# Causal attention: the mask moves from TensorE matmuls to VectorE's maxima and a GpSimd cut

### What is the reference?

```python
qkv = (xn @ qkv_w + qkv_b).reshape(b, s, 3, H, HD)        # s = 1024, H = 16 heads, HD = 8
scores = jnp.einsum('bhqd,bhkd->bhqk', q, k) / np.sqrt(HD)
causal = jnp.triu(jnp.ones((s, s), dtype=bool), 1)
scores = jnp.where(causal[None, None], -jnp.inf, scores)
attn_w = jax.nn.softmax(scores, axis=-1)
attn = jnp.einsum('bhqk,bhkd->bhqd', attn_w, v)
```

### What does the change do?

The mask matmuls of both passes are gone, and with them the loads of the identity and mask tiles at the start. In the first pass the maxima of blocks that contain the diagonal (32 of 48 a group) are taken by `tensor_tensor_reduce`: it adds a tile LATER (0, and -1e30 for later keys), writes the bf16 sum to a scratch tile, and returns the maximum. The scratch tiles alternate, and a wait on an earlier maximum keeps their writes in order. In the second pass GpSimd zeroes the later keys' exponentials of each diagonal block, 128x256 elements for a pair of heads, between ScalarE's exponential and the values matmuls, which now wait for a new semaphore `cut`. GpSimd's split of the next group's maxima stands between the two halves of its cuts.

```diff
@@ pe_max
-                                          KP[p][rows, pr, half * CH:half * CH + width], start=True, stop=not diag)
-                if diag:
-                    for part in range(2):
-                        for par in range(2):
-                            rows = slice(RT * par, RT * par + RT)
-                            at = width - P + 64 * part
-                            mm = nc.tensor.matmul(dst2[par][:, at:width], w["ident_h"][rows, part, :], w["mask_qk_h"][rows, part, 64 * part:P],
-                                                  start=False, stop=part == 1)
+                                          KP[p][rows, pr, half * CH:half * CH + width], start=True, stop=True)
@@ pe_scores
-                    if diag:
-                        for part in range(2):
-                            for par in range(2):
-                                rows = slice(RT * par, RT * par + RT)
-                                cols = P if part else 64
-                                mm = nc.tensor.matmul(SB[pr][:, par, off:off + cols], w["ident_h"][rows, part, :],
-                                                      w["mask_kq_h"][rows, part, 0:cols], start=False, stop=part == 1)
@@ pe_values
-                pe.wait_ge(sems["exp_done"], gi * NEX + ex_at[n] + 2)
+                if s2[n][3]:
+                    pe.wait_ge(sems["cut"], gi * NCUT + 2 * diags.index(n) + 2)
+                else:
+                    pe.wait_ge(sems["exp_done"], gi * NEX + ex_at[n] + 2)
@@ dve_max
-                    nc.vector.tensor_reduce(dst, SA[bank_at(gi, i, par) % 3][:, 0:width], AX.X,
-                                            ALU.max).then_inc(sems["scores1_read"], 1)
+                    src = SA[bank_at(gi, i, par) % 3][:, 0:width]
+                    if diag:
+                        if gi * NU + 2 * i + par - 1 > 0:
+                            dve.wait_ge(sems["scores1_read"], gi * NU + 2 * i + par - 1)
+                        nc.vector.tensor_tensor_reduce(out=SUMS[par][:, 0:width], in0=src, in1=LATER[:, CH - width:CH], scale=1.0,
+                                                       scalar=-3.0e38, op0=ALU.add, op1=ALU.max,
+                                                       accum_out=dst).then_inc(sems["scores1_read"], 1)
+                    else:
+                        nc.vector.tensor_reduce(dst, src, AX.X, ALU.max).then_inc(sems["scores1_read"], 1)
@@ new
+            def pool_cut(pool, gi, part):
+                for n in diags[part * len(diags) // 2:(part + 1) * len(diags) // 2]:
+                    off = s2[n][2]
+                    for pr in range(2):
+                        pool.wait_ge(sems["exp_done"], gi * NEX + ex_at[n] + pr + 1)
+                        block = EB[slot_at[n]][pr][:, :, off:off + P]
+                        nc.gpsimd.affine_select(out=block, in_=block, pattern=[[0, 2], [1, P]], compare_op=ALU.is_ge, fill=0.0,
+                                                base=0, channel_multiplier=-1).then_inc(sems["cut"], 1)
@@ run_attention, gpsimd
+                    t["pool_split"](pool, 0, 0, 0)
                     for g in range(GROUPS):
-                        t["pool_split"](pool, g, g % NB, 0)
                         if 0 < g <= GROUPS - NB:
                             pool.wait_ge(sems["pv_done"], g * NQ)
                             pool_v(pool, g + NB - 1, (g - 1) % NB)
                         if t["UNITS"] == 2:
                             t["pool_split"](pool, g, g % NB, 1)
+                        t["pool_cut"](pool, g, 0)
+                        if g + 1 < GROUPS and t["UNITS"] == 1:
+                            t["pool_split"](pool, g + 1, (g + 1) % NB, 0)
+                        t["pool_cut"](pool, g, 1)
+                        if g + 1 < GROUPS and t["UNITS"] == 2:
+                            t["pool_split"](pool, g + 1, (g + 1) % NB, 0)
@@ start
-                for name, of in halves:
-                    for r in (0, RT):
-                        src = a[of].rearrange("(h i) n -> i h n", h=2)
-                        sp.dma_start(w[name][r:r + RT, :, :], src).then_inc(s_halves, 16)
-                sp.wait_ge(s_halves, 16 * 2 * len(halves))
```

More of the change, by code:

```diff
@@ L103, in build @@
         early = ("cols", "qkv_w", "v_bias", "ident", "mean_w", "centre_w", "head_sel", "head_back")
-        halves = (("ident_h", "ident_b"), ("mask_qk_h", "mask_qk"), ("mask_kq_h", "mask_kq"))
         for name, shape, dt in (
@@ L113, in build @@
                 ("head_sel", [P, H], F32), ("head_back", [H, P], F32), ("sim_sum", [H, P], F32), ("iota", [P, CH // P, E], F32),
-                ("ident_h", [P, 2, P], BF16), ("mask_qk_h", [P, 2, P], BF16), ("mask_kq_h", [P, 2, P], BF16),
                 ("exp_sel", [E, E, P], BF16), ("bc_sel", [6 * DS, 2 * DS, P], BF16)):
@@ L280, in build @@
         ZEROS = work[:, 19, :]
+        LATER = work[:, 20, 0:CH]
+        SUMS = [work[:, 20, CH + i * CH // 2:CH + (i + 1) * CH // 2].bitcast(BF16) for i in range(2)]
         SA = [ps[:, i, :] for i in range(3)]
@@ L327, in attention @@
             NQ = len(s2)
+            diags = [n for n, u in enumerate(s2) if u[3]]
+            NCUT = 2 * len(diags)
             lastk = [max(u[1] for u in s2 if u[0] == qh) for qh in range(2)]
@@ L394, in attention @@
                 "scores1", "x_half", "scores1_read", "m_ready", "m_turned", "m_read", "m_chain", "m_part",
-                "v_ready", "scores2", "exp_done", "pv_done", "o_sb")}
+                "v_ready", "scores2", "exp_done", "cut", "pv_done", "o_sb")}
             loaded = [sem(f"{tag}_loaded{p}") for p in range(NB)]
@@ L516, in pe_scores @@
                         mm = nc.tensor.matmul(SB[pr][:, par, off:CH], KP[p][rows, pr, kc * P:(kc + 1) * P],
-                                              q_cols(p, 2 * pr + par, qh * CH + off, CH - off)[rows, :], start=True, stop=not diag)
-                    if diag:
-                        for part in range(2):
-                            for par in range(2):
-                                rows = slice(RT * par, RT * par + RT)
-                                cols = P if part else 64
-                                mm = nc.tensor.matmul(SB[pr][:, par, off:off + cols], w["ident_h"][rows, part, :],
-                                                      w["mask_kq_h"][rows, part, 0:cols], start=False, stop=part == 1)
+                                              q_cols(p, 2 * pr + par, qh * CH + off, CH - off)[rows, :], start=True, stop=True)
                     mm.then_inc(sems["scores2"], 1)
@@ L597, in dve_max @@
                 dve.wait_ge(sems["scores1"], gi * NP1 + i + 1)
-                pr, qt, half, width, _ = s1[i]
+                pr, qt, half, width, diag = s1[i]
                 unit, at = part_of(i)
@@ L651, in run_attention @@
             ahead = [min(2, GROUPS - 1 - g) for g in range(GROUPS)]
-            v_init, s_w2 = sem(f"{tag}_v_init"), sem(f"{tag}_w")
+            v_init, s_w2, s_later = sem(f"{tag}_v_init"), sem(f"{tag}_w"), sem(f"{tag}_later")
             s_init = [sem(f"{tag}_init{p}") for p in range(NB)]
@@ L702, in _ @@
                     nc.vector.memset(KP[0], 1.0).then_inc(s_init[0], 1)
+                    if causal:
+                        dve.wait_ge(s_later, 2)
                     for i in range(LEAD):
@@ L715, in _ @@
                 def _(pool):
+                    if causal:
+                        pool.memset(LATER, 0.0).then_inc(s_later, 1)
+                        pool.wait_ge(s_later, 1)
+                        diagonal = LATER[:, CH - P:CH].rearrange("p (a n) -> p a n", a=1)
+                        nc.gpsimd.affine_select(out=diagonal, in_=diagonal, pattern=[[0, 1], [-1, P]], compare_op=ALU.is_ge, fill=NEG,
+                                                base=0, channel_multiplier=1).then_inc(s_later, 1)
                     for p in range(1, NB):
@@ L732, in _ @@
                             t["pool_split"](pool, g, g % NB, 1)
-        s_w, s_halves, s_zero = sem("s_w"), sem("s_halves"), sem("s_zero")
+                        t["pool_cut"](pool, g, 0)
[4 more added lines that the diff above has]
+                            t["pool_split"](pool, g + 1, (g + 1) % NB, 0)
+        s_w, s_zero = sem("s_w"), sem("s_zero")
         s_gate, s_rows0 = [sem(f"s_gate{i}") for i in range(8)], sem("s_rows0")
```

### Where does the old version spend its time?

The page is one execution under the profiler, slowest core; times in us unless marked ns, Lnnn a source line. Parts: engine busy times, 40 slices in busy tenths (PEclk is TensorE's granted clock), DMA queues, the critical chain, the costliest instruction groups (busy, mean ns, idle before and its releaser), DMA issues. The chain is left out here.

```text
span 2688.1 us, 37988 instructions
## 1 busy us (share of the span) xinstructions
PE 2128.1 (79%) x13727; PEld 803.0 (30%) x13727; DVE 1868.3 (70%) x3014; ACT 1491.8 (55%) x2121; POOL 653.8 (24%) x889
## 2 busy tenths in 40 slices
PE   4489999987989565588778876773899999999974
PEld 2233333332434365123223322221122222222212
DVE  3478888853554343277777777782899999999943
ACT  4336666664555343245445544542377777777774
POOL 0100000000000245365666566662000000000000
PEclk9679999998999777699889989985699999999996
DMA  4531111103000022012122212221011101010003
GB/s 125 152 117 52 44 63 44 50 32 105 1 0 0 17 60 56 25 56 66 56 71 71 67 53 70 75 70 48 26 32 34 39 27 39 27 39 27 27 20 94
DMA packets 126770, 139.63 MB, mean 52 GB/s; under 512 B 31160, under 2 KB 88344, under 8 KB 126240
## 3 DMA queue, kind: packets, MB, share of 16 engines
q1 hardware_dynamic: 124544, 133.10, 16.6%
q0 software_dynamic: 2048, 4.20, 0.5%
HBM read 82.81 MB, written 52.82 MB: 50 GB/s over the span
## 5 line engine op out<-in xcount | busy, mean ns | idle before, releaser
L607 DVE TENSOR_REDUCE m_cat<-ps 128x1 f32<-128x512 f32 (+3 forms) x1824 | 1041.2, 628 | 123.1 <-PE ps L486 72.5
L580 ACT ACTIVATE work<-ps 128x1024 f32<-128x1024 f32 (+3 forms) x896 | 785.3, 932 | 385.8 <-PE ps L516 223.2
L486 PE MATMUL ps<-work 50*128 50x512 bf16 (+3 forms) x1792 | 509.6, 375 | 139.4 <-DMA work<-scratch_q 58.7
L547 PE MATMUL ps<-work 128*32 128x512 f32 (+3 forms) x3584 | 440.5, 564 | 0.7 <-ACT work L580 0.5
L1884 POOL TENSOR_TENSOR work<-work 128x512 f32<-128x512 f32 x256 | 325.1, 1275 | 133.9 <-DVE work L1787 112.1
L486 PEld LDWEIGHTS ps<-work 50*128 50x128 bf16 x1792 | 133.7, 93 | 675.1 <-DVE m_cat L607 522.0
L1547 PE MATMUL ps<-work,w_ident 128*128 128x512 f32 x512 | 294.4, 693 | 49.7 <-POOL work L1884 48.9
L516 PE MATMUL ps<-work 53*128 53x512 bf16 (+3 forms) x1792 | 282.5, 358 | 21.6 <-ACT work L580 13.8
L1673 ACT ACTIVATE ps<-work,a_neg 128x512 f32<-128x512 f32 x256 | 175.9, 688 | 205.3 <-DVE work L1787 202.6
L1775 DVE TENSOR_TENSOR work<-work,ps 128x1024 f32<-128x1024 f32 x128 | 154.2, 1205 | 150.5 <-PE ps L1540 121.1
L628 POOL CAST m_parts<-m_neg 40x128 bf16<-40x128 f32 x48 | 13.7, 285 | 883.2 <-DVE m_neg L619 883.2
(11 more groups left out here) (293 smaller groups left out, 2550.1 us busy)
## 6 DMA issues: line engine op xcount, KB each, us to landing
work<-scratch_c SPq DMA_DIRECT2D x128, 256.0 KB, 3.2
scratch_o<-work SPq DMA_DIRECT2D x64, 256.0 KB, 2.3
work<-scratch_k SPq DMA_DIRECT2D x128, 100.0 KB
work<-scratch_q SPq DMA_DIRECT2D x128, 100.0 KB
scratch_q<-work SPq DMA_DIRECT2D x48, 128.0 KB, 2.4
scratch_k<-work SPq DMA_DIRECT2D x48, 128.0 KB, 2.4
scratch_q<-w_W SPq DMA_DIRECT2D x48, 128.0 KB, 2.8
scratch_k<-w_W SPq DMA_DIRECT2D x48, 128.0 KB, 2.6
```

The costliest lines, as they stand in the source:

```text
L486: mm = nc.tensor.matmul(dst2[par][:, 0:width], q_cols(p, 2 * pr + par, qt * P, P)[rows, :], KP[p][rows, pr, half * CH:half * CH + width], ...
L547: mm = nc.tensor.matmul(OB[32 * j:32 * j + 32, off:CH], VP[p][:, kc, j, :], src, start=(kc == 0), stop=(kc == lastk[qh]))
L580: nc.scalar.activation(EB[slot_at[n]][pr][:, :, off:CH], SB[pr][:, :, off:CH], ACT.Exp, scale=SCALE).then_inc(sems["exp_done"], 1)
L607: nc.vector.tensor_reduce(dst, SA[bank_at(gi, i, par) % 3][:, 0:width], AX.X, ALU.max).then_inc(sems["scores1_read"], 1)
```

### How long did it take before?

| what | before |
|---|---|
| time, median of 3 runs | 2689.47 us (2688.93 to 2695.64) |
| time of the profiled execution | 2689.9 us |
| its span | 2688.1 us |
| TensorE busy, whole span | 2128.1 us (79%) |
| VectorE busy, whole span | 1868.3 us (70%) |
| ScalarE busy, whole span | 1491.8 us (55%) |
| GpSimd busy, whole span | 653.8 us (24%) |
| 350 to 450 us: TensorE, VectorE, ScalarE, GpSimd busy | 93.43, 86.76, 67.70, 7.23 us of 100 |
| 350 to 450 us: granted TensorE clock | 1.00 of full speed |
| the mask matmuls, first and last start | 122.2 us and 610.9 us |

### What happened to the run time?

Slower: a run takes 2.0% more time than it did.

| | before | after |
|---|---|---|
| median | 2689.39 us (4 runs) | 2743.02 us (2740.22 to 2748.75, 4 runs) |
| ratio to before, 95% interval | | 1.0198 [1.0183, 1.0214] |
| profiled execution, its span | 2689.9, 2688.1 us | 2748.75, 2747.0 us |
| granted clock, mean over the span | 0.895 | 0.865 |
| VectorE busy, whole span | 1868.3 us | 1873.1 us |

The account below looks back on a forecast made before the run. The prediction took VectorE alone to set the pace between 120 and 600 us once the mask matmuls are gone. Masked maxima 51 plus cuts 3 minus idle time 44 gave +10 us, about 2700 us, range 2664 to 2748 us.

Parts of the forecast that it names:

- VectorE's masked maxima cost 100 ns each, 51 us in all: First pass: 512 of 768 maxima become two-source operations; handing over the maximum adds 100 ns each, 51 us in all.
- The cuts cost 3 us, since the values matmuls have over a microsecond of slack: Second pass: GpSimd's 256 cuts, 0.4 to 0.8 us each, add 3 us, mostly in the last groups.
- Without the mask matmuls VectorE's idle time falls by 44 us: Between 120 and 600 us: VectorE's idle time before its maxima falls from 79 to about 35 us, saving 44 us.
- If TensorE's clock falls as it goes less busy, 2745 us is within reach: Slow-side case for the whole kernel: less busy TensorE loses clock, or the operation costs 190 ns more; 2745 us, no own chance.

### Why the prediction gave the right time for the wrong reason

The main cause of the slowdown is the order of GpSimd's queue. In 15 of the 16 groups a split that waits for the next group's maxima stands ahead of the cut of the first diagonal block in the second half of the queries. TensorE waits for that cut about 2.5 us in each of them, and behind the wait its granted clock falls from 1.00 to 0.50 (2.4 to 1.2 GHz) for 3.4 to 23.9 us. With the split moved behind that block's cuts (called the mended order below), and nothing else changed, the kernel took 2675.3 us instead of 2743.0, and beat the kernel before (ratio 0.9955 [0.9941, 0.9968]).

The forecast was 2700 us within 2664 to 2748, slightly slower, with chances 0.34 of faster and 0.48 of slower. The measured 2743 us lies inside, at the upper end, and the direction was forecast; but the sum said 10 us more and 54 were measured, and none of its three terms stands. That the measured time lies inside the range is luck.

- *VectorE's masked maxima cost 100 ns each, 51 us in all.* This step failed, and with it the reason for "slower". The maximum is indeed handed over by an instruction of its own, 83 ns, but that read runs beside the next main instruction: two masked maxima of 512 took 1.30 us and two plain ones 1.29. VectorE's busy time over the whole span rose by 4.8 us. With plain maxima in place of the masked ones the kernel took 2670.0 us against 2675.3 in the mended order, so they cost some 5 us there, and those are not clear of noise; in the order of the change it took 2752.3 against 2743.0. The Trainium skill, "VectorE: DVE Perf Modes", section "Two Vector instructions with no wait between them", says that an operation which also writes out its accumulator is two instructions; the trace agrees, with 512 reads beside 512 main instructions.
- *The cuts cost 3 us, since the values matmuls have over a microsecond of slack.* This step failed worst. The duration was right (405 ns measured, 0.4 to 0.8 estimated) and so was the slack (1.2 us behind the exponentials of the block that came late). The prediction asked how long a cut takes and never when it may start. The diff had the answer: in an in-order queue the cut inherits the wait of the split ahead of it, and that wait was already in the trace of before, where GpSimd stood for 20.27 us at the split (a wait that cost nothing then, because nothing behind it was needed soon). The term measured 75 us, by 2743.0 against 2668.1 us without any cuts; 68 of them are the order, and the 7 or so that are left in the mended order (2675.3 against 2668.1, little more than the spread of the runs) are the cuts as such.
- *Without the mask matmuls VectorE's idle time falls by 44 us.* The direction held, the size did not. With the mask matmuls taken out of the kernel before and nothing put in, the time fell by 17 us (2674.1 against 2690.9), VectorE's idle time from 79.1 to 63.5 us. The prediction took the 96.1 and 62.6 us of busy time of the mask matmuls as room that TensorE gains; over the whole kernel, TensorE's busy time fell by only 25 us (2128.1 to 2103.1) for 2048 matmuls fewer, since they ran beside other matmuls. It also counted as saved all 31.4 us of VectorE's waits that ended with a mask matmul; 8.5 of them stood before the first maximum of the stage, and much of the rest became waits that end with a score matmul (40.9 us before, 58.9 without the mask matmuls).
- *If TensorE's clock falls as it goes less busy, 2745 us is within reach.* The number is close and the clock did fall, but not for less work: with the same work in the mended order it reads 0.97 over 250 to 450 us (change: 0.76 and 0.78). What lowers it behind the wait is the idle stretch. When TensorE was given eight matmuls by zero weights just ahead of the wait, so that it idled 0.6 us instead of 2.5, the clock stayed at 1.00 for some 9 us behind it (0.95 in the mean of the middle stretch instead of 0.80) and the kernel took 2704.1 us, 39 us less with more work to do. Within the change itself, groups with the same wait took 30.7 us where the clock was low for 3.4 us, and 35.5 and 35.7 us where it was low for 23.9. The Trainium skill, "TensorE: Matmul & The Clock Gate", section "HAM oscillation — how this bites in real kernels", tells of a kernel that falls back to the low clock at a wait in every iteration and pays for it each time, with waits of 3 to 5 us. The trace agrees on the fall at every wait, once in each of 15 groups, and shows it behind waits of 2.46 us.

Put together by whole kernels, each step measured: without the mask matmuls 17 us less (2690.9 to 2674.1), with VectorE's masked maxima in and the loads of the mask tiles out 6 us less (2668.1; the stage then begins some 6 us earlier), with the cuts in the mended order 7 us more (2675.3), with the order of the change 68 us more (2743.0). The earlier begin had no term in the prediction.

Put together by the length of a group: 28.6 us before, 27.4 without any mask, 28.0 with masked maxima and cuts in the mended order, 30.3 with the cut late but TensorE kept busy, 32.7 in the change. So of the 68 us that the order cost, about half (2.4 us in 15 groups) is the clock and about half (2.3 us) the waits.

Left open: why plain maxima were a few microseconds slower than the masked ones in the order of the change, and how far the 7 us of the cuts in the mended order are waits of TensorE (3.5 us in its values matmuls' rows, with more idle time in its weight loads); why the clock still fell for 3.4 us now and then in kernels whose TensorE had no long idle stretch just before it; and why the falls behind the same wait lasted between 3.4 and 23.9 us.

### What carries over to other kernels?

When work is given to an engine that seems idle, read its queue in order and ask for each new instruction what the one ahead of it waits for: a wait of 20 us on an idle engine is free until something urgent is put behind it. Price a removed instruction by how the engine's busy time changes and not by its own group's busy time, since matmuls run beside each other; and price an added one by the distance between the starts of two in a row. A short idle stretch of TensorE that comes back every iteration can cost as much again in the clock as in the wait, and a busy share does not show it: look at matmuls per microsecond, or at the granted clock in windows of a few microseconds.

### What did the runs show of the hardware?

- Behind each of 15 idle stretches of 2.5 us, one a group, the granted clock was halved, and the low level outlasted most of them by far: 0.57, 0.50, 0.50, 0.50 and 0.66 in the five 3 us windows behind the one shown, with TensorE busy 2.7 to 3.0 us of each. With eight matmuls by zero weights, about 1.9 us of work, in front of the wait it read 1.00 in the two 3 us windows behind it.
- A combined add and maximum that writes 512 bf16 results and hands over the maximum costs VectorE no more time than a plain maximum of 512: 687 and 686 ns, with the 83 ns accumulator read hidden beside the next instruction.
- GpSimd zeroed the later keys in a 128x256 fp32 tile, a triangle in each of its two 128x128 blocks, in 405 ns, about the time of its copy of 128x256 (396 ns).
